# Graph layer on one core: every 64th tile of edges fetched row by row by SyncE instead of by a GpSimd gather

### What does this kernel compute?

```python
x = ...                                   # (6250, 256) float32
src = randint(0, 6250, (100000,))
dst = (6250 * uniform((100000,)) ** 2.0).astype(int32)
o = argsort(dst, stable=True); src, dst = src[o], dst[o]

def _gcn_layer(x, src, dst, norm, W, b, num_nodes):
    xw = x @ W
    msg = xw[src] * norm[:, None]
    out = segment_sum(msg, dst, num_segments=num_nodes)
    return out + b
h = elu(_gcn_layer(x, src, dst, norm, W1, b1, N))
h = elu(_gcn_layer(h, src, dst, norm, W2, b2, N))
x = x + h + attention(x)
x = x + experts(layernorm(x))
```

### What was edited?

Tiles 63, 127, ... (12 of 782) are no longer gathered by GpSimd. For these, SyncE loads the source numbers into registers and starts 128 transfers of one row of 1 KB into one of two side buffers behind the ring. It does so two or three rows at a time, after passing on each of 60 tiles of the 64 before. The ring keeps its 56 slots, GpSimd's gathers are numbered without the side tiles, and the table of slots is computed to match.

```diff
+EVERY_LOG = 6
+EVERY = 1 << EVERY_LOG
+SIDE, SIDE_TILES = 2, ET // EVERY
+ROWS_ONCE, SPREAD = 4, 60
...
+        side_src = sb(steps_ctx, "side_src", [SIDE_TILES, P], I32)
...
+                    sp.dma_start(side_src[:, :], e_src_rows[EVERY - 1:ET:EVERY, :]).then_inc(sem("side_src"), 16)
...
-                    link(v, "prp", v.tensor_scalar(turn_i[:, :], t_i[:, :], float(ROWS_INV), None, ALU.mult))
+                    link(v, "prp", v.tensor_scalar(side_i[:, :], t_i[:, :], EVERY_LOG, None, ALU.arith_shift_right))
+                    link(v, "prp", v.tensor_tensor(own_f[:, :], t_i[:, :], side_i[:, :], ALU.subtract))
+                    link(v, "prp", v.tensor_scalar(turn_i[:, :], own_f[:, :], float(ROWS_INV), None, ALU.mult))
                     link(v, "prp", v.tensor_scalar(turn_i[:, :], turn_i[:, :], 16, None, ALU.arith_shift_right))
-                    link(v, "prp", v.scalar_tensor_tensor(word_f[:, :], turn_i[:, :], -float(ROWS), t_i[:, :], ALU.mult, ALU.add))
+                    link(v, "prp", v.scalar_tensor_tensor(word_f[:, :], turn_i[:, :], -float(ROWS), own_f[:, :], ALU.mult, ALU.add))
+                    link(v, "prp", v.tensor_scalar(turn_i[:, :], t_i[:, :], EVERY - 1, None, ALU.bitwise_and))
+                    link(v, "prp", v.tensor_scalar(own_f[:, :], turn_i[:, :], float(EVERY - 1), None, ALU.is_equal))
+                    link(v, "prp", v.tensor_scalar(side_i[:, :], side_i[:, :], SIDE - 1, None, ALU.bitwise_and))
+                    link(v, "prp", v.scalar_tensor_tensor(side_f[:, :], side_i[:, :], float(ROWS), word_f[:, :], ALU.add, ALU.subtract))
+                    link(v, "prp", v.tensor_tensor(side_f[:, :], side_f[:, :], own_f[:, :], ALU.mult))
+                    link(v, "prp", v.tensor_tensor(word_f[:, :], word_f[:, :], side_f[:, :], ALU.add))
...
+        def own_tile(n):
+            return n + n // (EVERY - 1)
+
         def gathers(pool, layer, rows):
 
-            for n in range(ET):
+            for n in range(ET - SIDE_TILES):
                 if n >= ROWS:
-                    pool.wait_ge(sem(f"summed{layer}"), n - ROWS + NT)
+                    pool.wait_ge(sem(f"summed{layer}"), own_tile(n - ROWS) + NT)
+                t = own_tile(n)
                 pool.indirect_dma_start(rows[:, n % ROWS, :], None, table[layer],
-                                        bass.IndirectOffsetOnAxis(ap=srcs[:, n:n + 1], axis=0)
+                                        bass.IndirectOffsetOnAxis(ap=srcs[:, t:t + 1], axis=0)
                                         ).then_inc(sem(f"slot_{n % ROWS}"), 16)
 
+        def side_rows(sp, layer, j, lo, hi):
+
+            for r in range(lo, hi, ROWS_ONCE):
+                n = min(ROWS_ONCE, hi - r)
+                _, at = nc.values_load_multi_w_load_instructions(side_src[j:j + 1, r:r + n], engines=(SP_ENGINE,), min_val=0, max_val=NT * P - 1,
+                                                                 skip_runtime_bounds_check_because="a source is a row of the table")
+                for i in range(n):
+                    sp.dma_start(rows[r + i:r + i + 1, ROWS + j % SIDE, :], table[layer][bass.ds(at[i], 1), :]
+                                 ).then_inc(sem(f"side{layer}_{j % SIDE}"), 16)
+
         def tiles_here(sp, layer):
 
-            for n in range(ET):
-                sp.wait_ge(sem(f"slot_{n % ROWS}"), (n // ROWS + 1 + layer * -(-(ET - n % ROWS) // ROWS)) * 16)
+            for t in range(ET):
+                j, i = divmod(t, EVERY)
+                if i == EVERY - 1:
+                    sp.wait_ge(sem(f"side{layer}_{j % SIDE}"), (j // SIDE + 1) * P * 16)
+                else:
+                    n = t - j
+                    of = n % ROWS
+                    sp.wait_ge(sem(f"slot_{of}"), (n // ROWS + 1 + layer * -(-(ET - SIDE_TILES - of) // ROWS)) * 16)
                 sp.sem_inc(sem(f"here{layer}"), 1)
+                if j < SIDE_TILES and i < SPREAD:
+                    if i == 0 and j >= SIDE:
+                        sp.wait_ge(sem(f"summed{layer}"), (j - SIDE) * EVERY + EVERY - 1 + NT)
+                    side_rows(sp, layer, j, i * P // SPREAD, (i + 1) * P // SPREAD)
...
-            rows = sb(ph, "rows0", [P, ROWS, D])
+            rows = sb(ph, "rows0", [P, ROWS + SIDE, D])
```

More of the change, by code:

```diff
@@ L11 @@
 AX = mybir.AxisListType
-DVE_ENGINE, PE_ENGINE = mybir.EngineType.DVE, mybir.EngineType.PE
+DVE_ENGINE, PE_ENGINE, SP_ENGINE = mybir.EngineType.DVE, mybir.EngineType.PE, mybir.EngineType.SP
 P = 128
@@ L37 @@
 assert all((t * ROWS_INV) >> 16 == t // ROWS for t in range(ET))
+EVERY_LOG = 6
+EVERY = 1 << EVERY_LOG
+SIDE, SIDE_TILES = 2, ET // EVERY
+ROWS_ONCE, SPREAD = 4, 60
+assert ROWS + SIDE <= LOW and ROWS - NT > 1
 HEADS, HD = 8, 32
@@ L352, in gps_layer @@
             turn_i = sb(ph, "turn_i", [P, SG], I32)
+            side_i = sb(ph, "side_i", [P, SG], I32)
+            side_f = sb(ph, "side_f", [P, SG])
+            own_f = sb(ph, "own_f", [P, SG])
             word_f = sb(ph, "word_f", [P, SG])
@@ L411, in _ @@
                     sp.wait_ge(sem("words"), 16)
+                    sp.wait_ge(sem("side_src"), 16)
                     sp.wait_ge(sem("weights"), 9 * 16)
@@ L650, in tile_of @@
             word = t.value_load(words[0:1, s:s + 1], min_val=LOW, max_val=ET * LOW + LOW - 1)
-            return ((word & (LOW - 1)) * D).with_bounds(min_val=0, max_val=(ROWS - 1) * D), word >> 6
+            return ((word & (LOW - 1)) * D).with_bounds(min_val=0, max_val=(ROWS + SIDE - 1) * D), word >> 6
         def step_add(v, layer, s, block):
@@ L949, in gps_layer @@
             ctx_name[0] = "l1"
-            rows = sb(ph, "rows1", [P, ROWS, D])
+            rows = sb(ph, "rows1", [P, ROWS + SIDE, D])
             rows_flat = rows[:, :, :].rearrange("p r d -> p (r d)")
```

### Where does the old version spend its time?

One profiled execution on the slowest core, in us unless ns is written; L12 is line 12 of the kernel. 1 busy time (PEld: TensorE's weight loads), 2 busy tenths in 40 slices (PEclk: granted clock), 3 DMA queues, 4 the chain that ended last, 5 costly groups with the idle time before them and its releaser, 6 DMA issues. The chain is left out here.

```text
span 3736.5 us, 61546 instructions
## 1 busy us (share of the span) xinstructions
PE 2595.1 (69%) x11781; PEld 1818.0 (49%) x11781; DVE 1965.6 (53%) x5432; ACT 644.7 (17%) x1376; POOL 1974.9 (53%) x2132
## 2 busy tenths in 40 slices
PE   2276766766666678276666666666667679999996
PEld 2143443433443345133333333333335579999996
DVE  5154444444444446255555555555456866666664
ACT  2000000000000004010000000000003643444442
POOL 1535655656655642626656556666542425555552
PEclk9687777777877779577777777777779879999998
DMA  6312222222322221334444444444430245545554
GB/s 159 105 50 82 84 82 82 85 81 84 86 82 84 84 64 48 109 91 134 133 126 130 131 128 125 136 134 124 131 111 20 91 150 173 174 133 162 138 138 92
DMA packets 176961, 407.22 MB, mean 109 GB/s; under 512 B 38784, under 2 KB 95309, under 8 KB 168376
## 3 DMA queue, kind: packets, MB, share of 16 engines
q0 software_dynamic: 96800, 235.16, 24.1%
q1 hardware_dynamic: 45376, 106.13, 8.0%
q10 hardware_dynamic: 34552, 63.24, 5.1%
HBM read 329.66 MB, written 81.93 MB: 110 GB/s over the span
## 5 line engine op out<-in xcount | busy, mean ns | idle before, releaser
L625 POOL DMA_INDIRECT rows<-rows_layer,srcs x1564 | 1493.9, 955 | 1080.5 <-PE l_bank L665 676.1
L665 PE MATMUL l_bank<-rows,sel 128*128 x3332 | 1407.0, 538 | 926.0 <-issue 546.0
L665 PEld LDWEIGHTS l_bank<-rows,sel 128*128 128x128 f32 x3332 | 692.5, 249 | 1505.5 <-issue 1473.2
L658 DVE TENSOR_TENSOR acc<-acc,l_bank 128x256 f32 x1666 | 701.7, 421 | 1315.6 <-PE l_bank L665 874.7
L639 DVE TENSOR_SCALAR sel<-iota_n,dloc 128x128 f32<-128x128 f32 x1666 | 496.2, 298 | 80.4 <-issue 69.9
L1590 POOL DMA_INDIRECT sums<-ys,g_sum x112 | 183.1, 1635 | 192.4 <-DVE ys L1546 173.0
L1507 ACT ACTIVATE hr<-ffn_bank,vec 128x256 f32<-128x256 f32 x448 | 213.1, 476 | 389.5 <-PE ffn_bank L1448 357.9
L1446 PE MATMUL ffn_bank<-wh,hhi 128*128 128x256 f32 x896 | 257.7, 288 | 0.0
L1446 PE MATMUL ffn_bank<-xh,wh 128*128 128x256 f32 x896 | 251.8, 281 | 2.5 <-DVE xl L1522 2.5
L1448 PE MATMUL ffn_bank<-wh,hlo 128*128 128x256 f32 x896 | 253.1, 282 | 0.0
L1447 PE MATMUL ffn_bank<-xl,wh 128*128 128x256 f32 x896 | 251.5, 281 | 0.0
(11 more groups left out here) (282 smaller groups left out, 2572.0 us busy)
## 6 DMA issues: line engine op xcount, KB each, us to landing
wh<-w_hi SPq DMA_DIRECT2D x32, 1024.0 KB
wl<-w_lo SPq DMA_DIRECT2D x32, 1024.0 KB
rows<-rows_layer,srcs POOLq DMA_INDIRECT x1564
w_qkv<-wide ACTq DMA_DIRECT2D x49, 335.0 KB
w_hi<-whi ACTq DMA_DIRECT2D x49, 335.0 KB
w_lo<-wlo ACTq DMA_DIRECT2D x49, 335.0 KB
rows_layer<-acc SPq DMA_DIRECT2D x26, 256.0 KB, 2.1
rows_x<-acc SPq DMA_DIRECT2D x7, 910.0 KB
```

The source lines that it names most:

```text
L625: pool.indirect_dma_start(rows[:, n % ROWS, :], None, table[layer], bass.IndirectOffsetOnAxis(ap=srcs[:, n:n + 1], axis=0)).then_inc(sem(f ...
L658: v.tensor_tensor(to, to, step_ps[s % PSB][:, 0:D], ALU.add).then_inc(sem(f"added{layer}"), 1)
L665: t.matmul(step_ps[s % PSB][:, 0:D], sel[:, s % SELS, :], rows_flat[:, bass.ds(slot, D)], start=True, stop=True).then_inc(sem(f"summed{lay ...
```

### What were the times without the change?

| | before |
|---|---|
| median of 3 runs | 3729.59 us (3722.55 to 3734.65) |
| profiled execution | 3738.26 us, span 3736.5 us |
| TensorE busy, granted clock (mean) | 2595.1 us (69%), 0.801 |
| TensorE weight loads busy | 1818.0 us (49%) |
| VectorE busy | 1965.6 us (53%) |
| GpSimd busy | 1974.9 us (53%) |
| ScalarE busy | 644.7 us (17%) |
| DMA | 407.22 MB, mean 109 GB/s |

### Faster or slower?

Run time went up by 10.9%.

The changed kernel takes 4134.65 us (median of 8 runs, 4127.17 to 4148.29) against 3732.14 us before: 1.1085 times the time, 95% interval 1.107 to 1.1101, so 402 us slower. That lies far outside the predicted range.

A forecast was written before the change was run, and what follows sets the result against it. TensorE and VectorE were taken to set the pace, with gathered tiles lying ready. Fewer gathers gain 0, SyncE stays in time and VectorE's added operations cost 2 us: 3729.6 + 2, about 3732 us, range 3695 to 3800.

The forecast's parts named there:

- SyncE's time per tile: Edge phases: one register load and 2.13 row fetches at 0.42 us, 0.9 us, with the load perhaps 1.3, under 1.59 us.
- 2 us for the added VectorE operations: Before the first layer: about nine small chained VectorE operations add some 2 us.
- pauses of about 3 us of TensorE and VectorE that nothing shown released: Edge phase before the change: both engines, said to set the pace, pause about 3 us with no visible releaser.
- So tiles lie ready; TensorE and VectorE set the pace: Edge phase: GpSimd gathers ahead up to its limit of 7 slots and the current block, then waits for TensorE's sums.
- 24 gathers fewer: Both layers: 24 x 1.25 = 30 us less GpSimd time, all before waits for TensorE; gain 0, at most 2 or 3 us.
- The rival in the prediction: Edge phases: at 1.7 us per tile SyncE sets the pace, about 3890 us; no own chance, slower in all 0.35.
- The price halfway there: Edge phases: SyncE over the pace only in stretches, halfway to the 1.7 us case; near 3790 us, no own chance.

### Why was the prediction wrong?

**The main cause.** SyncE is the only engine that tells TensorE that a tile is there, and it does so in order with everything else in its program. The change put a register load and two or three row transfers between one count and the next: 1.62 us for a tile with two rows by the medians, and 2.07 us by the mean of all tiles that carry rows. The other engines had a tile in 1.59 us. So SyncE became the slowest in the loop. A tile had been counted 2.8 us after its gather started, and TensorE had started on it 31 us after the count; now it was counted 41 us after its gather started and TensorE started 0.2 us after the count (medians of the first layer). The sum comes out: in both layers 1440 tiles at 2.07 us and 124 without rows at 0.26 make 3013 us, the last matmuls of each layer end 21 us after the last count, and the matmuls of both layers took 2660 us before; 3013 + 42 - 2660 = 395 us, where the phases grew by 400 and the kernel by 402. Three runs show the cause from different sides. With no side rows fetched at all the kernel took 3711.3 us. With all 3072 row transfers kept, but from fixed addresses, without register loads and register arithmetic, it took 3746.1 us, so the transfers themselves add some 35 us. With no row transferred but three register loads per tile, 2.12 us per tile in the mean, it took 4192.4 us, against 4134.7 with the change. Half the rows per tile left 3769.2 us, not half the loss: the cost has a threshold, as a pace has.

**SyncE's time per tile, "with the load perhaps 1.3 us, under 1.59": wrong, and this step decided it.** The sum was 0.9 us for 2.13 row fetches and 0.4 us for the load. The fetches came out nearly as forecast, 0.41 to 0.45 us each where 0.42 was read from transfers in the experts, but by luck in the parts: the transfer took 0.225 us and not 0.33 to 0.39, and what stands around it 0.2 us and not 0.07. The load was the term without a row behind it: 0.70 us with its step to the next instruction, not 0.4, and nothing of it is hidden, as SyncE's next instruction starts only 0.04 us after the load ends. Its time depends on how many registers it fills: 0.44 us in the median for one row number in the kernel with half the rows, 0.66 for two, 0.85 for three. The Trainium skill, in "Runtime: NRT & Kernel Launch", section "Instruction fetch mechanics", gives some 200 ns per register for a TENSOR_LOAD, which the page describes as loading registers from HBM. These loads from SBUF agree with that figure for each further register, 0.19 to 0.22 us, and not for the first, 0.44 us. Of 60 tiles 52 have two rows and 8 three, so the medians alone give (52 x 1.62 + 8 x 2.23) / 60 = 1.70 us, already over 1.59. The sum's other term, 2 us for the added VectorE operations, doesn't show: the stretches outside the edge phases are 2.4 us shorter in sum than before.

**Adding medians was the second half of the same error.** SyncE's instructions sometimes take about 0.7 us each in place of 0.02 to 0.04, several in a row. The sum took none of this, though the prediction had quoted pauses of about 3 us of TensorE and VectorE that nothing shown released. Those pauses are made of the same thing: in the one from 572.6 to 575.4 us of the kernel before, three of TensorE's sequencer instructions take 0.69 to 0.71 us each and two of VectorE's 0.70. Such instructions of SyncE lift the mean of the tiles that carry rows from 1.70 us by medians to 2.07.

**"So tiles lie ready; TensorE and VectorE set the pace": right as far as waiting goes.** Before, a count comes 2.8 us after the gather's start and the tile is used 31 us after the count.

**24 gathers fewer, "estimated gain 0, at most 2 or 3 us": wrong.** Without the gathers of the side tiles and without SyncE's work the kernel gained 26 us (0.9931, interval 0.9915 to 0.9948). With 726 gathers left out of the kernel before it gained 615 us, though in neither did TensorE wait for rows. The reasoning took "does not wait for it" to mean "is not slowed by it". Each gather left out was worth 0.85 to 1.1 us: part is idle time before the matmuls (382 of the 615 us), part is the matmuls' own time at a higher granted clock (233 us). How a gather costs other engines time is open. With half the gathers the long sequencer instructions of TensorE (over 0.5 us each, in the two edge phases) went from 528 to 109 us; but with the change they fell to 83 us, though 1540 of 1564 gathers were still made, at a slower pace, and TensorE waited for SyncE. So they aren't shown to be the gathers' doing. Nor are they closely tied to a gather moment by moment: in the kernel before 65% of them start while a gather runs, and a gather runs 56% of the two phases. Nor do they stand near the loads of program code: in 300 to 1300 us 58% of them start within 5 us of the start of such a transfer (the queues of kind "instruction"), as would 60% of moments taken at random.

**The rival in the prediction** ("SyncE needs more than 1.59 us per tile, its load from SBUF being exposed each time") was the case that came. It was priced at 1.7 us per tile, 3890 us; 1.7 is what the medians give, and the mean was 2.07. Its formula would then give 3729.6 + 0.48 x 1440, about 4420 us, where 4134.7 was measured: it took 1.59 us as the pace of all tiles and left out that SyncE catches up in the tiles without rows and that TensorE, at the end of a layer, had been 57 to 60 us behind the last count before and was 21 us behind it after. The mechanism was seen, its chance was set too low, and the upper bound of 3800 us left it out. The price halfway there was also off: half of 0.11 x 1440 on 3729.6 is 3809 us and not 3790, which lies over that bound.

**A trap in the page after.** It shows TensorE's edge matmuls at 1668.9 us busy against 1407.0, which looks like slower matmuls as the cause. That goes with the granted clock, 0.66 in 300 to 1000 us against 0.76 before, where TensorE makes 1183 matmuls of all kinds instead of 1381. The run with three loads per tile, which changes nothing on TensorE, shows the same (1691.1 us), and with TensorE starting 0.2 us after a count the matmuls don't set the pace.

### What carries over to other kernels?

An engine that passes signals on in order is part of the loop, however idle the page shows it: before giving it work, add up its time per item, with each register load (here 0.44 us for one register and 0.2 us for each more) and each small transfer (here 0.41 to 0.45 us from a register address), by means rather than medians, and leave room under the pace of the others. Halving the work per item took back all but 32 of the 402 us here; an engine that announces nothing was not tried. And work that nobody waits for can still slow the engines that set the pace, as the gathers did; a run that leaves it out shows what it costs.

### What did the runs show of the hardware that was not expected?

- Sequencer instructions (register moves, checks, semaphore waits) normally take 0.02 to 0.15 us, and at times about 0.7 us each. Those over 0.5 us make up 536 us of TensorE's sequencer in the kernel before, 116 us with half the gathers and 91 us with the change. They often come on two engines together: 238 of VectorE's 361 in the edge phases of the kernel before overlap one of TensorE's, where a moment of 0.7 us taken at random would in 30% of the cases. The profile puts these pauses down to "issue".
- With half the gathers left out the granted clock in 300 to 1000 us was 1.00 (2.4 GHz) instead of 0.76. The idle time before an edge matmul was 0.12 us there (146.0 us over 1210 matmuls) instead of 0.25 (224.5 over 885).
- A transfer of one row of 1 KB costs SyncE 0.225 us, and one of 1024 KB from a register address 0.349 us: a thousand times the bytes cost the issuing engine half as much again.
- VectorE's addition took 421 ns in the mean in the kernel before, with half the gathers and with the change: the gathers don't slow this operation itself.
